# Slots without an edge point at a row of their own partition, not at row 0

## The edit

Partition p's empty slots get index 24p in place of 0. A column of 24p is made once on GpSimd. Each of the two index tables gets one more VectorE operation on [128, 416], (local number says empty) times 24p, and its last write becomes an addition of that.

```diff
+        spare_row = sb("spare_row", [128, 1])
...
-        unpacked = aflat[:, 0:CHUNKS]
+        unpacked, spare = aflat[:, 0:CHUNKS], aflat[:, CHUNKS:2 * CHUNKS]
...
+                nc.gpsimd.iota(spare_row[:, :], [[1, 1]], base=0, channel_multiplier=NODES // SLOTS,
+                               allow_small_or_imprecise_dtypes=True)
...
-                nc.vector.tensor_tensor(dst_idx[:, :], unpacked, rec_s[:, :, 0], ALU.add)
+                nc.vector.tensor_tensor(unpacked, unpacked, rec_s[:, :, 0], ALU.add).then_inc(unpack_own, 1)
                 dve.wait_ge(unpack_own, 4)
-                nc.vector.tensor_tensor(src_loc[:, :], src_loc[:, :], rec_s[:, :, 1], ALU.add)
+                nc.vector.tensor_tensor(src_loc[:, :], src_loc[:, :], rec_s[:, :, 1], ALU.add).then_inc(unpack_own, 1)
                 nc.vector.tensor_tensor(ew_s[:, :], bank[4][:, 0:CHUNKS], rec_s[:, :, 2], ALU.add)
+                dve.wait_ge(unpack_own, 6)
+                nc.vector.tensor_scalar(spare, src_loc[:, :], -1.0, spare_row[:, :], ALU.is_equal, ALU.mult).then_inc(unpack_own, 1)
+                dve.wait_ge(unpack_own, 7)
+                nc.vector.tensor_tensor(dst_idx[:, :], unpacked, spare, ALU.add)
...
-            nc.vector.tensor_copy(src_idx[:, :], spot)
             nc.vector.scalar_tensor_tensor(dst_loc[:, :], spot, -float(SLOTS), records, ALU.mult, ALU.add)\
                 .then_inc(unpack_own, 1)
-            dve.wait_ge(unpack_own, 8)
+            dve.wait_ge(unpack_own, 11)
+            nc.vector.tensor_scalar(free, dst_loc[:, :], 0.0, spare_row[:, :], ALU.is_equal, ALU.mult).then_inc(unpack_own, 1)
             nc.vector.tensor_scalar(dst_loc[:, :], dst_loc[:, :], -1.0, None, ALU.add)
+            dve.wait_ge(unpack_own, 12)
+            nc.vector.tensor_tensor(src_idx[:, :], spot, free, ALU.add)
```

More of the change, by code:

```diff
@@ L1282, in unpack_targets @@
             records = bank[6][:, 0:CHUNKS]
-            spot = flat[:, 6000:6000 + CHUNKS]
+            spot, free = flat[:, 6000:6000 + CHUNKS], flat[:, 6000 + CHUNKS:6000 + 2 * CHUNKS]
             nc.vector.tensor_scalar(spot, records, 1.0 / SLOTS, 0.5 / SLOTS - 0.5, ALU.mult, ALU.add).then_inc(unpack_own, 1)
-            dve.wait_ge(unpack_own, 5)
+            dve.wait_ge(unpack_own, 8)
             nc.vector.tensor_scalar(spot, spot, ROUND, None, ALU.add).then_inc(unpack_own, 1)
-            dve.wait_ge(unpack_own, 6)
+            dve.wait_ge(unpack_own, 9)
             nc.vector.tensor_scalar(spot, spot, ROUND, None, ALU.subtract).then_inc(unpack_own, 1)
-            dve.wait_ge(unpack_own, 7)
-            nc.vector.tensor_copy(src_idx[:, :], spot)
+            dve.wait_ge(unpack_own, 10)
             nc.vector.scalar_tensor_tensor(dst_loc[:, :], spot, -float(SLOTS), records, ALU.mult, ALU.add)\
                 .then_inc(unpack_own, 1)
-            dve.wait_ge(unpack_own, 8)
+            dve.wait_ge(unpack_own, 11)
+            nc.vector.tensor_scalar(free, dst_loc[:, :], 0.0, spare_row[:, :], ALU.is_equal, ALU.mult).then_inc(unpack_own, 1)
             nc.vector.tensor_scalar(dst_loc[:, :], dst_loc[:, :], -1.0, None, ALU.add)
+            dve.wait_ge(unpack_own, 12)
+            nc.vector.tensor_tensor(src_idx[:, :], spot, free, ALU.add)
         def keep_weights(dve):
```

## The computation

```python
h = relu(_layernorm(x)); x = x + _L0(h, src, dst, edge_weight)   # out[src] += w * (h @ W)[dst], + bias
h = relu(_layernorm(x)); x = x + _L1(h, edge_index)              # norm, two GCN convolutions, 256 -> 512 -> 256
h = relu(_layernorm(x)); x = x + _L2(h, edge_index, edge_weight) # two weighted GCN convolutions
h = relu(_layernorm(x)); x = x + _L3(h, src, dst)                # attention: softmax of scores over the source
# a convolution:
msg = h[src_f] * norm[:, None]
out = segment_sum(msg, dst_f, n) + b
```

## The kernel as it stood

| what | before |
|---|---|
| time, median of 3 runs | 5005.49 us |
| the profiled execution's own time | 5002.66 us |
| its span | 5000.9 us |
| mean granted TensorE clock, as a share of full speed | 0.881 |
| busy: TensorE matmul / VectorE / ScalarE / GpSimd | 85% / 66% / 32% / 62% of the span |
| indirect DMA queue: packets, MB, share of 16 engines | 173600, 492.91, 36.4% |
| GpSimd gathers (L891): table x2080, table_pt x416, table_src x416 | 2012.4, 406.4, 402.4 us busy |
| TensorE's waits in L954 for a gather of a table, all five passes | 155.2 us, 364 times |

### One profiled run, no edit

One profiled execution on the slowest core, in us unless ns is written; L12 is line 12 of the kernel. 1 busy time (PEld: TensorE's weight loads), 2 busy tenths in 40 slices (PEclk: granted clock), 3 DMA queues, 4 the chain that ended last, 5 costly groups with the idle time before them and its releaser, 6 DMA issues. The chain is left out here.

```text
span 5000.9 us, 95009 instructions
## 1 busy us (share of the span) xinstructions
PE 4271.1 (85%) x14285; PEld 2476.0 (50%) x14286; DVE 3294.6 (66%) x9212; ACT 1575.8 (32%) x5824; POOL 3120.6 (62%) x3147
## 2 busy tenths in 40 slices
PE   2999899948999988888978988789788999799996
PEld 1666555525555422222553334333347777576765
DVE  5676888867888657775345555566535666477775
ACT  5533222222222200000220001000026777566664
POOL 2884677736777447774037775677727777366664
PEclk9999999979999999999975566555679999899998
DMA  2100333333333357774023334333324333366665
GB/s 79 28 2 8 94 99 99 99 65 98 99 95 95 80 154 209 209 210 122 0 72 105 105 105 91 98 105 105 105 59 124 102 103 104 77 184 186 184 186 147
DMA packets 212830, 536.40 MB, mean 107 GB/s; under 512 B 57349, under 2 KB 88287, under 8 KB 212758
## 3 DMA queue, kind: packets, MB, share of 16 engines
q0 software_dynamic: 173600, 492.91, 36.4%
q1 hardware_dynamic: 35338, 41.28, 2.6%
q10 hardware_dynamic: 3820, 1.43, 0.1%
HBM read 501.79 MB, written 33.38 MB: 107 GB/s over the span
## 5 line engine op out<-in xcount | busy, mean ns | idle before, releaser
L891 POOL DMA_INDIRECT G<-table,stage x2080 | 2012.4, 968 | 1204.4 <-issue 662.7
L954 PE MATMUL bank<-G,sel 128*125 128x256 f32 (+2 forms) x4160 | 1847.2, 539 | 270.4 <-DMA G<-table,stage 155.2
L954 PEld LDWEIGHTS bank<-G,sel 128*125 128x125 f32 x4160 | 826.9, 228 | 1371.6 <-issue 495.6
L988 DVE TENSOR_TENSOR acc<-bank,acc 125x257 f32 (+2 forms) x1248 | 641.0, 514 | 459.4 <-PE bank L954 323.1
L1208 PE MATMUL bank<-G,acc 125*128 125x416 f32 x1600 | 719.1, 531 | 154.6 <-ACT acc L1244 83.2
L891 POOL DMA_INDIRECT G<-table_src,stage x416 | 402.4, 967 | 261.6 <-DVE stage L871 161.2
L863 ACT ACTIVATE stage<-src_idx 128x4 int32 (+1 forms) x416 | 82.6, 201 | 1505.8 <-PE bank L954 1466.8
L1244 ACT ACTIVATE acc<-acc,G 125x128 f32<-125x128 f32 x800 | 281.7, 392 | 782.9 <-DVE acc L1218 774.1
L891 POOL DMA_INDIRECT G<-table_pt,stage x416 | 406.4, 977 | 129.3 <-issue 127.1
L1208 PEld LDWEIGHTS bank<-G,acc 125*128 125x128 f32 x1600 | 270.0, 189 | 299.8 <-issue 179.1
L1519 DVE SCALAR_TENSOR_TENSOR G<-bank,wa_b 128x258 f32<-128x258 f32 x624 | 264.0, 423 | 206.6 <-PE bank L1503 198.4
(11 more groups left out here) (276 smaller groups left out, 5666.5 us busy)
## 6 DMA issues: line engine op xcount, KB each, us to landing
G<-table,stage POOLq DMA_INDIRECT x2080
G<-table_pt,stage POOLq DMA_INDIRECT x416
G<-table_src,stage POOLq DMA_INDIRECT x416
table<-acc SPq DMA_DIRECT2D x25, 250.0 KB
table<-acc SPq DMA_DIRECT2D x50, 125.0 KB
records_s<-acc POOLq DMA_INDIRECT x225, 2.7
table_pt<-hbuf SPq DMA_DIRECT2D x25, 126.0 KB
table_src<-acc SPq DMA_DIRECT2D x1, 3149.4 KB
```

The lines of the kernel that those rows point to most:

```text
L891: pool.indirect_dma_start(gathered(width, r), None, table, bass.IndirectOffsetOnAxis(ap=stage[:, r:r + 1], axis=0))\
L954: nc.tensor.matmul(bank[r % NPS][0:P, 0:width], sel[:, r % NSEL, :], gathered(width, r), start=True, stop=True).then_inc(summed, 1)
L988: nc.vector.tensor_tensor(row, summed_in, row, ALU.add).then_inc(added, 1)
```

## A guess before measuring

GpSimd was taken to set the pace in passes like table3, one gather in 1.25 us, except at their ends. A gain of 25 us against about 2 us of added operations gave 4982 us, range 4968 to 4996.

## On the chip

Run time went down by 0.71%.

The changed kernel took 4969.42 us, the median of 4 runs (4964.49 to 4974.08), against 5005.48 us for the kernel before (the median of 4 by then); the ratio is 0.9929, with a 95% interval of 0.9916 to 0.9942. That is 36 us less. The profiled execution took 4972.78 us, with a span of 4971.1 us in place of 5000.9 us, at a mean granted clock of 0.879 in place of 0.881.

The account below looks back on a forecast made before the run.

Parts of the forecast that it names:

- The mechanism: At the end of each pass, wholly empty chunks are slow from reading row 0 repeatedly; spreading gives back about 5 us.
- 1.67 us for a chunk: At the end of a pass, a wholly empty chunk costs 1.67 us, and 1.25 us with the reads spread.
- 12 or 13 of them in every pass: Wholly empty chunks at the end of a pass: 12 or 13, giving back about 5 us.
- the passes bound by TensorE and VectorE: Passes bound by these engines give less than 5 us each; 25 us in all, of at most 35 us.
- The 2 us for the table_src pass: End of the table_src pass: longer rows still moved at 159 GB/s, so the gain is 2 us or so.
- The half-empty chunks: Inside a pass they read row 0 some 58 times each; the 16 buffers ahead should hide that, counted as nothing.
- The added operations: Two new and two changed operations on 416 columns, before the first pass and at its end, cost about 2 us.
- The rival that rows 24 apart collide: Rows 24 apart collide in HBM as one row does: nothing won, 2 us remain, clock may add some, about 5009 us.

## Review

### Why the prediction was right, and where its sum was off

**The mechanism was right.** The prediction said that the wholly empty chunks at the end of each pass are slow because all their descriptors read row 0, and that the change takes this away. It forecast 4982 us (4968 to 4996), and the measured time is 4969.42 us. The cause of the gain is that the 11 to 13 gathers at the end of a pass, which had all read one row one after the other, no longer do. With every added operation kept and the empty slots left on row 0 the kernel took 4996.81 us, where the kernel before took 5000.67 us on the same chip; with all of them on row 1600 it took 4995.51 us; with half on row 0 and half on row 1600, 4968.3 us. In the profiled executions, the last matmul of a pass came 8.8 to 12.5 us after the last gather before the change, and 3.2 to 10.9 us after it. Over the seven passes that is 33.0 us less.

**The limit is reads of one row, not bytes.** With all empty slots on row 0 the table3 pass ended at 78 GB/s with rows of 1 KB, and the table2 pass at 156 GB/s with rows of 2 KB. Both are 13.1 ns for a row (1024 / 78 and 2048 / 156), so 128 of them take 1.68 us, where GpSimd issues a gather every 1.25 us. The prediction's 1.67 us for a chunk was right. Each such gather falls behind by 0.43 us. The prediction took 12 or 13 of them in every pass; counted from the inputs it is 13 in the two passes by source and 11 in the five by target, which makes 5.6 and 4.7 us. The lags lost 6.2, 4.8, 5.0, 5.8 and 5.8 us in the passes over table0 to table4, and 3.8 us in the table_pt pass.

**What the prediction left open: how many rows it takes.** It named one row read over and over as the cause and did not say whether that means inside one gather or from gather to gather. When each chunk had a row of its own, shared by all of its 128 descriptors, the kernel took 4968.25 us, as fast as with 128 rows; the DMA share rose only from 0.36 to 0.48. The slowness needs gathers in succession on the same row. The DMA packets in the traces show why: with another row for each chunk the reads of one gather still took 1.54 us at the end of the table3 pass (0.79 us with 128 different rows), more than the 1.25 us between gathers, but the next gather's reads began 0.27 us before they ended. At 103 GB/s a row of 1 KB came every 9.9 ns in all, faster than the 13.1 ns that a single row gives. What it is in the memory that two gathers on one row have to share is not shown. It is not the row alone: with half of the empty slots on row 0 and half on row 1600 the table1 pass, with rows of 1028 bytes, was as slow as with one row (85 GB/s, a lag of 8.1 us), while the other six were fast.

**The mis-sized term: the passes bound by TensorE and VectorE.** The sum took 25 us in all, out of a possible 35, since passes bound by other engines would give less than 5 us each. In the table0 and table1 passes the gathers went out over 546 and 561 us, against 520 us in the table3 pass, where GpSimd sets the pace. Yet their ends gave 6.2 and 4.8 us, about as much as the 5.8 us of the table3 pass. What ends a pass is its last gathers, whatever bounded its body. The 2 us for the table_src pass was near: its lag fell by 1.6 us. The lags gave 33.0 us where 25 were counted.

**The half-empty chunks counted for nothing, rightly.** With those left on row 0 and only the wholly empty ones spread the kernel took 4969.71 us. The prediction's 58 reads of row 0 in each were too few: 3248 empty slots less 13 or 11 whole chunks of 128 leave 63 to a tile by source and 74 by target. That changes nothing here.

**The added operations were sized about right.** At the end of the first pass, VectorE spent 3.32 us from the first operation of the unpacking to the next norm before (1067.18 to 1070.50), and 3.90 us after (1062.17 to 1066.07), so 0.58 us more. Before the first pass the chain from its first operation to the end of the block grew from 4.44 us (503.65 to 508.09) to 5.40 us (502.69 to 508.09). Together 1.5 us, forecast as 2 us. By luck the first 1.0 us does not show in the spans: the chain began earlier by as much in the profiled execution of the change, and the first gather started at 509.4 us both times.

**What the sum did not have: the clock gave some back.** The matrix products between the table1 and table2 passes took 100.4 us in place of 92.9 us. Their second 10 us ran at a granted clock of 0.50 (1.2 GHz) with 16 matmul instructions, against 1.00 (2.4 GHz) with 29. The fall came with the earlier end of the pass: in the profiled executions with 128 adjacent rows and with only the wholly empty chunks spread the same 10 us also stood at 0.50, with 16 instructions (100.4 and 100.3 us for the stage), and with all empty slots left on row 0 it stood at 1.00, with 29. It does not come every time: with another row for each chunk the pass ended as early, and the stage took 95.2 us with a clock of 0.95 and 28 instructions there, though TensorE had done 13 instructions in the 10 us before, as in the three that fell. What decides it was not found. So in the profiled execution of the change, of 33.0 us, 7.5 us went back there. With 3.0 us gained in the issue of the table_src pass and 1.3 us net in the other passes and stages (2.3 us of it gained in the issue of the table1 pass), the sum is the 29.8 us by which the spans differ.

**The rival that rows 24 apart collide did not come about.** With the 128 rows adjacent instead, the kernel took 4972.47 us, and both versions kept the DMA share at 0.34 to 0.38 to the end of the table3 pass. The Trainium skill's page "DMA: Bandwidth & Descriptors", in the section on latency and other measured facts, has measured DMA copies between HBM tensors that slow down at row pitches of large powers of two (2 MiB and more in its figures), and says that padding the pitch by a few KiB cures it. No run here had such a pitch, so nothing here bears it out or speaks against it. Here neither 1 KB nor 24 KB between the rows cost anything (107 and 103 GB/s in the last full stretch), while a distance of zero did.

**What stays open.** The rows themselves account for 24 to 29 us of the measured 36: the kernels with all empty slots on one row took 4996.81 us (row 0) and 4995.51 us (row 1600), and those with other rows 4968.25 to 4972.47 us on the same chips. The two slow ones were in turn 3.9 and 5.6 us faster than the kernel before on the same chip, with intervals of the ratio that end at 1.0001 and 0.9999. If that is real it goes with the changed code. Part of it is in the table_src pass, whose gathers were issued in 587.4 us with all slots on row 0, against 589.9 us before; which part of the code does it was not found. The remaining 3 to 8 us look like a difference between measurements: beside the experiments the kernel before took 5000.67 and 5001.08 us, not 5005.48, and the fast kernels gained 28 to 33 us on it. The changed kernel itself was not run again there.

### What to carry to other kernels

Padding slots of a gather that all name the same row are not free: several gathers in succession on one row ran at 1.68 us each here where different rows let them go at 1.25 us, and at the end of a pass nothing hides it. Another row for each gather (4968.25 us) or another for each partition (4969.42 us) cured it in every pass. Two rows in place of one cured it in six passes of seven only. And count the end of each pass by its last gathers and their lag, not by what bounds the body.

### What the runs showed of the hardware

- Descriptors that read one HBM row in gather after gather came at 13.1 ns a row, both for rows of 1 KB (78 GB/s) and of 2 KB (156 GB/s), with the DMA engines at a share of 1.00 and 0.84.
- It made no difference which row it was (4996.81 us with row 0, 4995.51 us with row 1600).
- The same 128 descriptors on one row cost little when the next gather used another one: a DMA share of 0.48 in place of 0.36, at 103 GB/s. Their reads took 1.54 us in place of 0.79 us, and overlapped with those of the next gather by 0.27 us.
- Two rows, 64 descriptors each, ran as fast as 128 in six of seven passes (0.95 us for the reads of a gather in the table3 pass), and as slowly as one row in the pass over rows of 1028 bytes (2.26 us, 85 GB/s).
- In three of the four kernels whose table1 pass ended with a lag of about 4 us in place of 8.8, the stage behind it had 10 us more at a granted clock of 0.50 and took 100.3 to 100.4 us in place of 92.9 us; in the fourth it took 95.2 us.
